# Recurrence: one matmul per gate for the x products of both halves, biases folded into U, one sigmoid for two gates, weights loaded one stage earlier

**Profile.** How to read it: one execution, slowest core, us unless ns; L and a number is a source line. 1 busy time by engine, 2 the same in 40 slices (tenths; PEclk the granted TensorE clock), 3 DMA queues, 4 the chain that set the end, 5 groups by cost and what they waited for, 6 DMA issues and landing times. The chain is left out here.

```text
span 2422.5 us, 49682 instructions
## 1 busy us (share of the span) xinstructions
PE 1862.2 (77%) x11819; PEld 1651.4 (68%) x11819; DVE 1450.6 (60%) x6174; ACT 1364.4 (56%) x3589; POOL 1073.9 (44%) x1491
## 2 busy tenths in 40 slices
PE   6867789886556421999999993667975589889995
PEld 5756688774444320999999992457964478889994
DVE  6965999847787512344444435982149856566665
ACT  4565988834566521566666552441026767767664
POOL 3555777730577775555555555662012200002220
PEclk9988999975555555999999996786556789999998
DMA  4021444411222414222222214539812000000003
GB/s 144 0 66 50 123 119 121 118 46 61 66 80 67 130 53 105 66 76 75 77 74 75 71 47 145 166 108 169 144 53 62 25 7 0 0 1 0 0 0 140
DMA packets 247361, 177.74 MB, mean 73 GB/s; under 512 B 93191, under 2 KB 213317, under 8 KB 247244
## 3 DMA queue, kind: packets, MB, share of 16 engines
q1 hardware_dynamic: 229836, 142.55, 22.4%
q0 software_dynamic: 17408, 33.87, 4.4%
HBM read 123.61 MB, written 54.82 MB: 74 GB/s over the span
## 5 line engine op out<-in xcount | busy, mean ns | idle before, releaser
L1520 POOL DMA_INDIRECT choices<-y,rows x288 | 286.5, 995 | 225.1 <-ACT y L1550 154.9
L1193 POOL DMA_INDIRECT sorted_tokens<-work x256 | 250.8, 980 | 158.5 <-DVE work L1304 81.5
L1583 PEld LDWEIGHTS banks<-w,hidden 128*128 128x128 f32 x2304 | 268.1, 192 | 5.5
L1583 PE MATMUL banks<-w,hidden 128*128 128x128 f32 x2304 | 268.5, 275 | 0.0
L1635 PE MATMUL banks<-small 128*128 128x128 f32 x1536 | 244.8, 297 | 26.4 <-DVE small L1690 24.5
L369 PE MATMUL banks<-ident,small 128*128 128x128 f32 x640 | 120.9, 307 | 171.9 <-ACT small L357 112.5
L1635 PEld LDWEIGHTS banks<-small 128*128 128x128 f32 x1536 | 198.0, 197 | 53.6 <-DVE small L1690 28.2
L1701 POOL COPY work_again<-small 128x128 f32 x128 | 48.9, 382 | 399.8 <-DVE small L1690 399.8
L1628 PE MATMUL banks<-ab_tiles,small 128*128 (+1 forms) x1536 | 220.2, 281 | 6.2 <-DMA small<-L_ffn_V_o 6.2
L369 PEld LDWEIGHTS banks<-ident,small 128*128 128x128 f32 x640 | 75.3, 154 | 202.8 <-ACT small L357 103.4
L1628 PEld LDWEIGHTS banks<-ab_tiles,small 128*128 128x128 f32 x1536 | 199.1, 198 | 6.6 <-DMA small<-L_ffn_V_o 6.6
(11 more groups left out here) (253 smaller groups left out, 4757.8 us busy)
## 6 DMA issues: line engine op xcount, KB each, us to landing
small<-L_conv_protein_pair SPq DMA_DIRECT2D x128, 256.0 KB
rows<-sorted_tokens SPq DMA_DIRECT2D x72, 260.0 KB, 2.8
work_again<-choices SPq DMA_DIRECT2D x32, 512.0 KB, 3.9
work_again<-L_conv_protein_pair SPq DMA_DIRECT2D x32, 512.0 KB, 7.6
x_tiles<-x SPq DMA_DIRECT2D x32, 256.0 KB, 3.6
work<-x SPq DMA_DIRECT2D x32, 256.0 KB, 2.9
after_mixture<-x_tiles SPq DMA_DIRECT2D x32, 256.0 KB, 2.2
work_again<-after_mixture SPq DMA_DIRECT2D x32, 256.0 KB, 2.7
```

The costliest lines, as they stand in the source:

```text
L1193: pool.indirect_dma_start(out=self.sorted, out_offset=bass.IndirectOffsetOnAxis(ap=where[:, u % 4, t, k:k + 1], axis=0), in_=rows[:, u % 4 ...
L1520: pool.indirect_dma_start(out=self.out, out_offset=bass.IndirectOffsetOnAxis(ap=rows[:, u, t, E + 1:ROW].bitcast(U32), axis=0), in_=y[:, u ...
L1583: last = pe.matmul(out[:, t * P:(t + 1) * P], hidden[:, u % 2, h, t * P:(t + 1) * P], w2[:, u % 2, h * P:(h + 1) * P], start=h == 0 and t ...
```

**Starting point.**

| What | Value |
|---|---|
| Time, median of three runs | 2411.43 us |
| The profiled execution's own time | 2424.22 us |
| Its span in the trace | 2422.5 us |
| Busy over the span: TensorE, VectorE, ScalarE, GpSimd | 77%, 60%, 56%, 44% |
| Combine stage's last copy starts, recurrence's first instruction | 1939.78 us, 1940.70 us |
| TensorE's idle time before its first matmul with U, put down to the load of V_o | 6.2 us |
| First and last load of ScalarE's tables at line 1661 (8 in all; line 1662 has 8 too) | 1941.0 us, 2143.3 us |
| The test's last instruction on VectorE | 2380.86 us |
| Four records with 256 moving columns (line 975): TensorE busy, weight loads busy | 1.12 us, 0.73 us |

**Reference program.**

```python
x = x + _L1_conv_ref(...)                  # the output stage of this is "combine"
t = tokens(x)                              # 256 chunks of 64 steps, read as one sequence
...                                        # t = layer-normed tokens
for each step:
    i = sigmoid(x @ U_i + b_i + h @ V_i)
    o = sigmoid(x @ U_o + b_o + h @ V_o)
    g = tanh(x @ U_c + b_c + h @ V_c)
    c_new = h * c + i * g                  # the f gate is computed and not used
    h_new = o * tanh(c_new)
```

**Patch.** For each gate one matmul takes both halves of x as 256 moving columns. The sums of a gate lie side by side in one bank, gates c and i together and gate o in the next bank, so TensorE waits for ScalarE's read of half 0 before it adds h @ V of half 1. The products with x of gates c and i come between the two halves, that of gate o behind the second. U_c, V_c and b_c are doubled, so that tanh(z) = 2 sigmoid(2z) - 1, and gates c and i of a half go through one sigmoid of 256 elements; c is kept at half its size (tanh is taken with scale 2). The stored x is raised by one and U shifted, so that the matmul adds the bias. Weights are loaded into a fixed part of `small` from the beginning of the combine stage and folded at its end (`double`, `shift`, `fold`); the recurrence no longer waits for a load. Left out below: constants, the test's factors of four, and the removed bias rows of the setup.

```diff
-    def keep_raised(self, act, n, u):
+    def keep_raised(self, act, n, u, out=None):
         self.turned.ready(act, n)
         cols = G * self.width
-        self.kept.done(act.activation(self.zt[:, u % 2, 0:cols], self.chip.banks[:, self.banks[u % 2], 0:cols],
-                                      ACT.Identity, bias=1.0))
...
-    small = Carve(chip.small)
+    small = Carve(chip.small[:, 0:CELL_WEIGHTS])
...
                 lin.load(sp)
+                follow.cell.load(sp)
...
                             + follow.vector(dve))
+                follow.cell.double(dve)
+                follow.cell.fold(dve)
...
                 engine_loop(pe, GROUPS, 4, [(lambda n, u: norm.turn(pe, n, u % 2), 0), (project, 1)] + follow.tensor(pe))
+                gated.ready(pe, GROUPS - 1)
+                follow.cell.shift(pe)
...
-            self.norm.keep(act, n, u, out=self.xt[:, bass.ds(n * G, G), :].rearrange("p g n -> p (g n)"))
+            self.norm.keep_raised(act, n, u, out=self.xt[:, bass.ds(n * G, G), :].rearrange("p g n -> p (g n)"))
...
-        def bank(s, par, g):
-            return banks[:, 2 * s + par, g * P:(g + 1) * P] if g < 2 else banks[:, 4 + 2 * s + par, 0:P]
-        def prime(k, step, par, s):
-            self.read.free(pe, base + (k * HALVES + s))
-            for g, gate in enumerate(GATES):
-                pe.matmul(bank(s, par, g), cell.u_w[gate], cell.xt[:, bass.ds(step + s * STEPS, 1), :]
-                          .rearrange("p a n -> p (a n)"), start=g != 1, stop=False)
+        def prime(k, step, par, gates):
+            x = cell.xt.rearrange("p (s t) n -> p s t n", s=HALVES)[:, :, bass.ds(step, 1), :].rearrange("p s t n -> p (s t) n")
+            for g in gates:
+                pe.matmul(cell.sums(par, g), cell.u_w[:, g, :], x, start=g != 1, stop=True, skip_group_check=True)
         def finish(k, par, s):
             self.stepped.ready(pe, base_h + (k * HALVES + s))
-            for g, gate in enumerate(GATES):
-                last = pe.matmul(bank(s, par, g), cell.v_w[gate], cell.h[:, 1 - par, s, :], start=False, stop=g > 0)
+            if s > 0:
+                self.read.ready(pe, base + (k * HALVES + (s - 1)))
+                pe.sem_inc(cell.paced_pe, 1)
+            for g in range(len(GATES)):
+                last = pe.matmul(cell.sums(par, g)[:, s, :], cell.v_w[:, g, :], cell.h[:, 1 - par, s, :], start=False,
+                                 stop=True, skip_group_check=True)
                 if g > 0:
                     self.summed.done(last)
@@ -1640,13 +1647,17 @@
             for u in range(UNROLL):
                 step = i * UNROLL + u
                 k = step - self.first
-                for s in range(HALVES):
-                    finish(k, u % 2, s)
-                    if not (last and u == UNROLL - 1):
-                        prime(k + 1, step + 1, (u + 1) % 2, s)
-        for s in range(HALVES):
-            prime(0, self.first, 0, s)
+                more = not (last and u == UNROLL - 1)
+                finish(k, u % 2, 0)
+                if more:
+                    self.read.free(pe, base + ((k + 1) * HALVES + (HALVES - 1)))
+                    prime(k + 1, step + 1, (u + 1) % 2, (0, 1))
+                finish(k, u % 2, 1)
+                if more:
+                    prime(k + 1, step + 1, (u + 1) % 2, (2,))
+        self.read.free(pe, base + (HALVES - 1))
+        prime(0, self.first, 0, (0, 1, 2))
...
                 self.summed.ready(act, n * 2)
-                act.activation(cell.g[:, s, :], banks[:, 2 * s + par, 0:P], ACT.Tanh, bias=col(cell.chip, "cell_c"))
-                self.opened.done(act.activation(cell.io[:, s, 0, :], banks[:, 2 * s + par, P:2 * P], ACT.Sigmoid,
-                                                bias=col(cell.chip, "cell_i")))
+                pair = banks[:, 2 * par, :].rearrange("p (g s n) -> p g s n", g=2, s=HALVES)[:, :, s, :]
+                self.opened.done(act.activation(cell.open[:, s, 0:2, :], pair, ACT.Sigmoid))
                 self.summed.ready(act, n * 2 + 1)
-                self.read.done(act.activation(cell.io[:, s, 1, :], banks[:, 4 + 2 * s + par, 0:P], ACT.Sigmoid,
-                                              bias=col(cell.chip, "cell_o")))
+                self.read.done(act.activation(cell.open[:, s, 2, :], cell.sums(par, 2)[:, s, :], ACT.Sigmoid))
                 self.carried.ready(act, n)
-                self.bounded.done(act.activation(cell.g[:, s, :], cell.c[:, s, :], ACT.Tanh))
+                self.bounded.done(act.activation(cell.g[:, s, :], cell.c[:, s, :], ACT.Tanh, scale=2.0))
...
-                i, o = cell.io[:, s, 0, :], cell.io[:, s, 1, :]
+                g, i, o = (cell.open[:, s, gate, :] for gate in range(3))
                 self.stepped.ready(dve, nh)
                 dve.tensor_tensor(cell.hc[:, s, :], cell.h[:, 1 - par, s, :], cell.c[:, s, :], ALU.mult
                                   ).then_inc(self.links, 1)
                 self.opened.ready(dve, n)
-                dve.tensor_tensor(cell.ig[:, s, :], i, cell.g[:, s, :], ALU.mult).then_inc(self.links, 1)
+                dve.scalar_tensor_tensor(cell.ig[:, s, :], g, -0.5, i, ALU.add, ALU.mult).then_inc(self.links, 1)
...
+    def load(self, sp):
+        for g, gate in enumerate(GATES):
+            k = slice(g * P, (g + 1) * P)
+            sp.dma_start(self.raw[:, k], self.p[f"U_{gate}"]).then_inc(self.loaded, 16)
+            sp.dma_start(self.v_w[:, g, :], self.p[f"V_{gate}"]).then_inc(self.loaded, 16)
+            sp.dma_start(self.total[0:1, k], row(self.p[f"b_{gate}"])).then_inc(self.loaded, 16)
+    def double(self, dve):
+        dve.memset(self.less_mean, -1.0 / P)
+        dve.memset(self.one_row, 1.0 / P)
+        dve.wait_ge(self.loaded, 16 * 3 * len(GATES))
+        dve.tensor_scalar(self.raw[:, 0:P], self.raw[:, 0:P], 2.0, None, ALU.mult)
+        dve.tensor_scalar(self.total[0:1, 0:P], self.total[0:1, 0:P], 2.0, None, ALU.mult)
+        dve.tensor_scalar(self.v_w[:, 0, :], self.v_w[:, 0, :], 2.0, None, ALU.mult).then_inc(self.doubled, 1)
+    def shift(self, pe):
+        pe.wait_ge(self.doubled, 1)
+        pe.matmul(self.constant, self.less_mean, self.raw, start=True, stop=False)
+        pe.matmul(self.constant, self.one_row, self.total, start=False, stop=True).then_inc(self.summed, 1)
+    def fold(self, dve):
+        dve.wait_ge(self.summed, 1)
+        dve.tensor_tensor(self.u_w.rearrange("p g n -> p (g n)"), self.raw, self.constant, ALU.add)
...
+    def sums(self, par, g):
+        at = g % 2 * HALVES * P
+        return self.chip.banks[:, 2 * par + g // 2, at:at + HALVES * P].rearrange("p (s n) -> p s n", s=HALVES)
...
-            @block.sync
-            def _(sp):
-                for gate in GATES:
-                    sp.dma_start(cell.u_w[gate], p[f"U_{gate}"]).then_inc(w_in, 16)
-                    sp.dma_start(cell.v_w[gate], p[f"V_{gate}"]).then_inc(w_in, 16)
...
-                pe.wait_ge(w_in, 96)
```

More of the change, by code:

```diff
@@ L145 @@
 COL = {"l0_ln_w": 0, "l1_ln_w": 1, "l1_ln_b": 2, "l0_lnc_w": 3, "l1_lnc_w": 4, "l1_lnc_b": 5,
-       "moe_g": 8, "moe_b": 16, "moe_b1": 24, "cell_c": 56, "cell_i": 57, "cell_o": 58, "eps_ln": 59, "eps_twice": 60, "eps_square": 61}
-N_COLS = 59
+       "moe_g": 8, "moe_b": 16, "moe_b1": 24, "one": 58, "eps_ln": 59, "eps_twice": 60, "eps_square": 61}
+N_COLS = 56
 def setup(nc, chip, par):
     rows = chip.small[0:N_COLS, 0:P]
-    one_row = {name: par[name] for name in ("l0_ln_w", "l1_ln_w", "l1_ln_b", "cell_c", "cell_i", "cell_o")}
+    one_row = {name: par[name] for name in ("l0_ln_w", "l1_ln_w", "l1_ln_b")}
     half_row = {"l0_lnc_w": par["l0_lnc_w"], "l1_lnc_w": par["l1_lnc_w"], "l1_lnc_b": par["l1_lnc_b"]}
@@ L182, in _ @@
                 dve.memset(rows, 0.0).then_inc(zeroed, 1)
+                dve.memset(col(chip, "one"), 1.0)
                 dve.memset(col(chip, "eps_ln"), EPS_LN)
@@ L377, in keep @@
         self.kept.done(act.copy(out, self.chip.banks[:, self.banks[u % 2], 0:cols]))
-    def keep_raised(self, act, n, u):
+    def keep_raised(self, act, n, u, out=None):
         self.turned.ready(act, n)
         cols = G * self.width
-        self.kept.done(act.activation(self.zt[:, u % 2, 0:cols], self.chip.banks[:, self.banks[u % 2], 0:cols],
-                                      ACT.Identity, bias=1.0))
+        if out is None:
+            out = self.zt[:, u % 2, 0:cols]
+        self.kept.done(act.activation(out, self.chip.banks[:, self.banks[u % 2], 0:cols], ACT.Identity, bias=1.0))
 def load_tiles(sp, dst, src, arrived):
@@ L978, in _, with __init__ @@
                 engine_loop(pe, GROUPS, 4, [(lambda n, u: norm.turn(pe, n, u % 2), 0), (project, 1)] + follow.tensor(pe))
+                gated.ready(pe, GROUPS - 1)
+                follow.cell.shift(pe)
 class TurnTokens:
-    def __init__(self, chip):
-        self.chip = chip
+    def __init__(self, chip, p):
+        self.chip, self.p = chip, p
```

(46 more changed lines are left out.)

**Effect.** Faster: a run takes 1.7% less time than it did.

The changed kernel takes 2371.75 us (median of eight runs, 2364.44 to 2383.1) against 2411.6 us for the kernel before in the same comparison: ratio 0.9832, 95% interval 0.9809 to 0.9856. That is 39.9 us less; the forecast was 2372 us.

What follows compares the result with a forecast made beforehand. The prediction took ScalarE and VectorE in turn to set the beat, TensorE close behind, with its new wait between halves making the step 2.87 us. Gains of 19 + 10 + 8 + 2 = 39 us gave 2372 us, between 2350 and 2396.

Steps and rivals of the forecast that it cites:

- Table loads: Turns of the warm loop: sigmoid first leaves one ScalarE table load instead of two, 8 x 1.3, about 10 us less.
- Clock: TensorE's granted clock, 0.90 over the warm stretch: half the pause at turns costs less clock, about 8 us less.
- the beat of a step: Both recurrence passes: a step takes 2.87 us against 3.02, about 19 us less over 128 steps.
- a ring through TensorE's new wait for ScalarE's read of half 0: Between the halves in both passes: 0.75 us finish to open, 1.37 to the next, 0.75 to read's end, 2.87 us.
- The opening's length: ScalarE's single activation of 256 elements for two gates: about 0.47 us, first opening to i*g 0.50 instead of 0.64 us.
- the wait that the forecast feared: Handshake between the halves pushes the step over 3.1 us, same loads left: 2425 us; chance of slower 0.05.
- The start: Way into the recurrence: earlier weight load saves about 5 of TensorE's 6.2 us wait, combine's end adds 3; 2 us less.
- the 3 us forecast: End of combine: doubling, two matmuls and the fold add about 3 us on the path.
- Raising x cost nothing: Raising the stored x costs nothing, since it rides in a copy that already exists.

**Why the time was forecast rightly, and where the reasons were not.**

**The main cause.** The change gave 39.9 us (2411.6 to 2371.75), and the first pass of the recurrence, the warm pass, gave 32.1 of them: 219.9 to 187.8 us from its first to its last tanh. 18.1 us of that lie at the turns of its loop, where ScalarE loads one activation table instead of two and TensorE's clock no longer drops behind them, and 14.0 us in half steps of 1.40 instead of 1.51 us, since the openings no longer carry a bias column. The kernel before with only the sigmoid put ahead of the tanh took 2392.75 against 2413.61 us. The changed kernel with gates c and i on two sigmoids took 2376.09 us, and with a bias column on each sigmoid besides 2411.43 us. One matmul for both halves and one sigmoid for two gates gave nothing that can be measured: with the one or the other undone the kernel took 2372.0 and 2376.09 us, in ratio to before 0.9828 and 0.983 against 0.9832. Whether one sigmoid for two gates would have shortened the half step with the bias columns kept was not run.

**Table loads, 10 us forecast, right.** In the loop before, the tanh that came first brought a load of 1283 ns and the sigmoid another; with sigmoid first the later tanh needs none. A turn with one load costs 1.44 us over the half steps' beat, one with two loads 2.88 at full clock, so seven turns give 10.1 us. The forecast counted eight turns; the loop has seven, and the eighth pair of loads stands at the start. The Trainium skill, in "ScalarE: Activation LUTs", What ACT_TABLE_LOAD costs, gives 1283 ns for the load, as the trace has it, and a drain of about 1380 ns on top, 2.66 us for a switch. That drain is not seen here: the sigmoid starts 0.01 us behind the load's end, and a whole turn with one load costs 1.44 us.

**Clock, 8 us forecast, met.** The loop before lost 28.1 us at its seven turns; 20.2 are the two loads at 1.44 us each, and 7.9 are not. TensorE stood for 2.8 us at each turn. Behind five of the seven it then ran at a granted clock of 0.50, which is its lower level of 1.2 GHz, and six weight loads took 1.40 us instead of 0.75; these turns cost 3.9 to 5.2 us, the two without it 2.9. With one load a turn all turns cost alike, and the clock of the warm pass rises from 0.94 to 0.99. The mechanism is the one that was forecast, but the 8 us came with no working, and the 0.90 that the forecast read as the warm pass's clock took in the end of combine, so that the size was met is in part luck.

**The step that failed: the beat of a step.** The forecast had one bound for both passes, a ring through TensorE's new wait for ScalarE's read of half 0, 2.87 us a step instead of 3.02, and 19 us over 128 steps. Measured are 14.0 us in the half steps of the warm pass and 1.1 in the main pass, 15 in all, where the forecast has 9.6 in each. The size is near and the mechanism is another. Both passes after the change beat at VectorE's own ring: tanh, h, h*c, i*g, c. It is 1.40 us in the warm pass and 1.54 in the main pass, where a wait for a result slot and a semaphore step come between tanh and h. The main pass was on this ring before the change as well, so a shorter opening could give it nothing. With the wait for a slot and the semaphore step moved ahead of the wait for tanh, and nothing else, the changed kernel took 2351.11 us and the main pass 180.4 instead of 198.3 us. The forecast read one half step of the warm pass and took it for both; a half step of the main pass beside it would have shown the bound.

**The opening's length.** The forecast took 0.47 us for the activation of 256 elements. It took 0.365 us, no longer than one of 128 with a bias (0.35 to 0.37 us), because a bias column costs 0.1 us: the same sigmoid of 128 takes 0.27 us without. The Trainium skill says in the same section that each per-partition pointer operand adds about 93 ns, and the trace agrees. Folding the biases, which the forecast gave no term, is the part that carries the half step. It also keeps the new wait between the halves harmless: with gates c and i on two sigmoids and a bias column on each of the three TensorE stood 54.9 us for ScalarE's read instead of 8.0, every second half step took 1.75 us, and the gain was gone. So the wait that the forecast feared is real, but in the changed kernel it is off the path of the half steps: the 8.0 us are six waits at turns of the warm loop and one at its end. A binding wait and a longer opening on one side and a main pass that gains on the other nearly cancelled.

**The start, 2 us forecast, 5.9 measured.** From the start of combine's last copy to the first tanh it is 6.68 us after and 12.57 before; 1.0 us of the difference is the first of the table loads saved, since the kernel before with only sigmoid first has 11.60. The load of the weights is off the path; the fold ends 1.9 us behind the end of combine's last copy, less than the 3 us forecast, since the doubling runs while ScalarE and TensorE still finish the last tiles. The wait left at the first matmul is 1.0 us instead of 6.2. From the end of that copy to the first matmul with U it is 2.4 us in place of 5.6, which gives 3.2 us; the forecast had 2. The rest it did not count: 1.1 us in the matmuls ahead of the first opening, of which six records with U replace twelve, and 1.7 between that opening and the first tanh. Raising x cost nothing, as forecast: the last copy takes 0.60 us against 0.59. The first half step of the warm pass, which takes 2.61 us after, gives 1.2 us of this back.

**The number.** By stages the forecast is 19, 10, 8 and 2 us, and 15, 10, 8 and 6 were measured. The step was put 4 us too high and the start 4 us too low, so that 2372 was met within a microsecond is luck; single executions of the changed kernel lie between 2364 and 2383 us.

What stays open: keeping both loads out of the loop gave the whole kernel before 20 us by the medians (interval 15 to 33), where its warm pass and the way into it, from combine's last copy to the first tanh, fell by 28. The profiled executions of the two differ by 26.7 us, and the stages ahead of the recurrence take up to 14 us more in some executions than in others, which is the likely reason. Why they do, and why the stages behind the main pass end 2.3 us sooner after the change, no run shows.

**What to carry to other kernels.**

In a loop over small operations that several engines pass around, find the ring that closes each pass of it, and do so for every pass: a part that is shortened off that ring gives nothing, as the main pass showed. Look at the turn of the loop as well as at its beat, for table loads inside a loop are paid at every turn, and one activation placed first or ahead of the loop can take them out. A wait or a semaphore step in front of an operation on the ring is best put where its engine is idle anyway; here that alone was worth 20.6 us. And a forecast for two passes needs a half step read from each.

**What was not expected.**

A bias column makes a ScalarE activation of 128 elements 0.1 us longer: 0.27 us without and 0.36 with it. A wait and a semaphore step between the wait for tanh and h on VectorE cost 0.14 us in each of 128 half steps; what each of the two costs was not measured apart. And the same pause of TensorE, 2.8 us, cost different turns of one loop different amounts, 2.9, 3.9 to 4.0 and 5.2 us, by the clock that was granted behind it (1.00, 0.89 and 0.79 over the 16 us from the turn on), while with one load in place of two all turns cost alike, 1.44 us.
